# All value projections ahead of the first attention unit, and probability-value products two key steps at a time

**Trace summary.** How to read it: one execution, slowest core, us unless ns; L and a number is a source line. 1 busy time by engine, 2 the same in 40 slices (tenths; PEclk the granted TensorE clock), 3 DMA queues, 4 the chain that set the end, 5 groups by cost and what they waited for, 6 DMA issues and landing times. The chain is left out here.

```text
span 1395.0 us, 23805 instructions
## 1 busy us (share of the span) xinstructions
PE 1165.9 (84%) x6194; PEld 530.8 (38%) x6195; DVE 922.0 (66%) x1743; ACT 672.8 (48%) x1291; POOL 420.4 (30%) x391
## 2 busy tenths in 40 slices
PE   5599989989999998999899899999798839998000
PEld 3023323333332332333233233332496528887000
DVE  4588777877877777687687678783276654444344
ACT  1046656665665666566566567677332202222012
POOL 4313314133141331413224042100121435551775
PEclk9579999999999999999999999999898959999555
DMA  2532240331404124033240403504450015554344
GB/s 93 107 46 49 39 94 17 58 86 23 70 21 84 44 41 93 12 63 78 28 74 14 91 29 46 104 2 138 136 152 31 1 36 146 152 151 118 93 137 134
DMA packets 67754, 102.12 MB, mean 73 GB/s; under 512 B 10592, under 2 KB 57312, under 8 KB 64608
## 3 DMA queue, kind: packets, MB, share of 16 engines
q1 hardware_dynamic: 60768, 82.48, 25.9%
q0 software_dynamic: 6912, 18.88, 5.2%
HBM read 69.61 MB, written 31.46 MB: 72 GB/s over the span
## 5 line engine op out<-in xcount | busy, mean ns | idle before, releaser
L466 DVE TENSOR_REDUCE halfmax<-rowmax_ps 128x1 f32<-128x512 f32 x1024 | 635.3, 682 | 208.5 <-PE rowmax_ps L288 207.9
L431 ACT ACTIVATE probs<-scores_ps 128x512 f32<-128x512 f32 x1024 | 531.4, 608 | 347.5 <-PE scores_ps L299 326.6
L288 PE MATMUL rowmax_ps<-k_st,q_st 96*128 96x512 bf16 x1024 | 403.2, 395 | 33.6 <-DMA q_st<-parts_dram 17.5
L299 PE MATMUL scores_ps<-q_st,k_st 98*128 98x512 bf16 x1024 | 390.8, 385 | 29.8 <-ACT probs L431 19.2
L311 PE MATMUL acc_ps<-probs,v_sb 128*32 128x512 f32 x2048 | 278.0, 615 | 0.1
L299 PEld LDWEIGHTS scores_ps<-q_st,k_st 98*128 98x128 bf16 x1024 | 100.0, 98 | 293.8 <-ACT probs L431 171.8
L288 PEld LDWEIGHTS rowmax_ps<-k_st,q_st 96*128 96x128 bf16 x1024 | 100.7, 98 | 170.3 <-DVE halfmax L466 77.2
L550 POOL TENSOR_TENSOR term_c<-raw,cos_sb 128x512 f32<-128x512 f32 x31 | 39.4, 1269 | 308.2 <-DVE swapped L460 308.2
L1080 POOL DMA_INDIRECT rows<-rows_dram,fetch_ids x80 | 75.8, 948 | 74.2 <-PE rows_t_ps L1105 40.6
L1116 PE MATMUL gate_up_ps<-weights,rows_t 128*128 x320 | 79.1, 391 | 4.5 <-issue 4.5
L255 PE MATMUL misc_ps<-xt_sb,w_sb 128*128 128x512 f32 x128 | 72.4, 693 | 11.2 <-DMA xt_sb<-in_x_t 7.3
(11 more groups left out here) (145 smaller groups left out, 1017.7 us busy)
## 6 DMA issues: line engine op xcount, KB each, us to landing
parts_dram<-part SPq DMA_DIRECT2D x192, 64.0 KB
k_st<-parts_dram SPq DMA_DIRECT2D x96, 128.0 KB, 4.6
q_st<-parts_dram SPq DMA_DIRECT2D x96, 128.0 KB, 7.6
out_dram<-result SPq DMA_DIRECT2D x40, 256.0 KB, 2.2
xt_sb<-in_x_t SPq DMA_DIRECT2D x9, 1024.0 KB, 6.4
weights<-in_gate_up SPq DMA_DIRECT2D x2, 2048.0 KB, 10.1
x_q<-in_x SPq DMA_DIRECT2D x8, 512.0 KB, 5.0
rows_dram<-x SPq DMA_DIRECT2D x8, 512.0 KB, 3.1
```

The source lines that it names most:

```text
L288: nc.tensor.matmul(rowmax_ps[r % BANKS][:, :], q_st[par][0:ROWS, qt // 4, g, qt % 4 * P:(qt % 4 + 1) * P], k_st[par][0:ROWS, g, kh * HALF: ...
L299: nc.tensor.matmul(scores_ps[i % BANKS][:, :], k_st[par][:, g, s % KT * P:(s % KT + 1) * P], q_st[par][:, s // KT, g, :], start=True, stop ...
L431: nc.scalar.activation(probs[vs % 2][:, g, :], scores_ps[(vs * HG + g) % BANKS][:, :], ACT.Exp, scale=SCALE).then_inc(probs_ready, EXP_COUNT)
L466: nc.vector.tensor_reduce(halfmax[:, qt % 4, g, kh:kh + 1], rowmax_ps[r % BANKS][:, :], AX.X, ALU.max, negate=True).then_inc(rowmax_read, 1)
```

**Timings so far.**

| what | value |
|---|---|
| runs | 1404.37, 1399.5, 1396.39 us; median 1399.5 |
| profiled execution, its own time | 1396.91 us |
| its span, granted clock | 1395.0 us, 0.913 |
| PE, PEld busy | 1165.9 us (84%), 530.8 us (38%) |
| DVE, ACT, POOL busy | 922.0 us (66%), 672.8 us (48%), 420.4 us (30%) |

**Reference program.**

```python
# x: (4, 1024, 256); 16 heads of 16; all float32
qkv = (x @ w_qkv).reshape(Bc, Lc, 3, H, HD)
q, k, v = (qkv[:, :, 0], qkv[:, :, 1], qkv[:, :, 2])
q = rope(transpose(q, (0, 2, 1, 3)), Lc); k = rope(transpose(k, (0, 2, 1, 3)), Lc)
v = transpose(v, (0, 2, 1, 3))
att = softmax(einsum('bhqd,bhkd->bhqk', q, k) * scale)
out = einsum('bhqk,bhkd->bhqd', att, v)          # then reshape and @ w_proj
x = layernorm(x + attention(x))
x = layernorm(x + experts(x))                    # 16 experts, the best 2 of each token, and a shared one
```

**Patch.** The value projection is no longer made unit by unit (64 columns of weights, 16 matmuls). It is made once for a batch, for all heads (256 columns), in `CHUNKS` = 4 chunks of two key tiles: four chunks of batch 0 around the first query and key projections, and one chunk in each of the 12 steps of the opening unit for the three other batches, in the score banks, which the opening unit does not use. The results wait in `attn`, in the place that the unit's own output takes later. The input of the other batches is loaded into `probs` buffers. There are four `probs` buffers instead of two, and `values` makes the eight products of two steps in one go, every second step. Some constants of the later stages move to SBUF that becomes free after attention.

```diff
-        w_sb = sb("w_sb", [P, 2, 3 * HG * HD])
+        w_sb = sb("w_sb", [P, 2, 2 * HG * HD])
+        wv_sb = sb("wv_sb", [P, 2, D])
...
-        probs = [sb(f"probs{p}", [P, HG, HALF]) for p in range(2)]
+        probs = [sb(f"probs{p}", [P, HG, HALF]) for p in range(PROBS)]
+        early_x = [probs[p][:, :, :].rearrange("p g n -> p (g n)").rearrange("p (c t) -> p c t", c=2) for p in range(2)]
...
@@ sync
-                    sp.wait_ge(v_ready, u + 3)
+                    sp.wait_ge(qk_ready, u * 2 + 6)
                     load_w(u + 3)
                     if par:
+                        if not this:
+                            sp.wait_ge(v_ready, CHUNKS)
                         load_x((u + 3) // GROUPS % B)
+                        if not this:
+                            sp.wait_ge(v_ready, 2 * CHUNKS)
+                            load_early_x(3)
...
             sp.dma_start(sin_sb[:, :], sin_t).then_inc(consts, 16)
-            sp.wait_ge(v_ready, 1)
+            for c in range(2):
+                load_wv(c)
+            load_early_x(1)
+            load_early_x(2)
+            sp.wait_ge(qk_ready, 2)
             load_w(1)
@@ tensor
-            def project_v(v):
-
-                for t in range(KT):
+            def project_v(i):
+
+                batch, t2 = i // CHUNKS, i % CHUNKS * 2
+                if i % CHUNKS == 0:
+                    if batch == 0:
+                        pe.wait_ge(wv_loaded, 2 * 16)
+                    else:
+                        pe.wait_ge(early_loaded[(batch - 1) % 2], (batch + 1) // 2 * 16)
+                source = xt_sb[:, :, :] if batch == 0 else early_x[(batch - 1) % 2]
+                if i >= BANKS:
+                    pe.wait_ge(v_copied, i - (BANKS - 1))
+                for t in range(2):
                     for c in range(2):
-                        last = nc.tensor.matmul(misc_ps[:, t * HG * HD:(t + 1) * HG * HD], xt_sb[:, c, t * P:(t + 1) * P],
-                                                w_sb[:, c, 2 * HG * HD:3 * HG * HD], start=(c == 0), stop=(c == 1))
+                        last = nc.tensor.matmul(scores_ps[i % BANKS][:, t * D:(t + 1) * D], source[:, c, (t2 + t) * P:(t2 + t + 1) * P],
+                                                wv_sb[:, c, :], start=(c == 0), stop=(c == 1))
                 last.then_inc(v_ready, 1)
...
             def values(v, par, s, first=False):
 
-                step = v * STEPS + s
-                pe.wait_ge(probs_ready, v * (STEPS * HG * EXP_COUNT) + (s * HG + HG) * EXP_COUNT)
+                pe.wait_ge(probs_ready, v * (STEPS * HG * EXP_COUNT) + (s * HG + 2 * HG) * EXP_COUNT)
...
-                for g in range(HG):
-                    last = nc.tensor.matmul(acc_ps[g * VW:(g + 1) * VW, :], v_sb[par][:, s % KT, g, :],
-                                            probs[s % 2][:, g, :], start=(s % KT == 0), stop=(s % KT == KT - 1),
-                                            skip_group_check=True)
-                last.then_inc(pv_done, 1)
+                for t in range(s, s + 2):
+                    for g in range(HG):
+                        last = nc.tensor.matmul(acc_ps[g * VW:(g + 1) * VW, :], v_sb[par][:, t % KT, g, :],
+                                                probs[t % PROBS][:, g, :], start=(t % KT == 0), stop=(t % KT == KT - 1),
+                                                skip_group_check=True)
+                    last.then_inc(pv_done, 1)
...
+                    if opening and s - CUT < (B - 1) * CHUNKS:
+                        project_v(CHUNKS + s - CUT)
                     if this and s == STEPS:
-                        values(u, par, STEPS - 1)
-                    elif exists and vs > 0:
-                        values(v, vpar, vs - 1, first=opening)
+                        values(u, par, STEPS - 2)
+                    elif exists and vs > 0 and vs % 2 == 0:
+                        values(v, vpar, vs - 2, first=opening)
...
-                    if s == CUT + 6 and this and after:
-                        pe.wait_ge(raw_copied, u * 2 + 6)
-                        project_v(u + 2)
...
-            project_v(0)
+            for i in range(BANKS):
+                project_v(i)
@@ scalar
-            def copy_v(v, first=False):
-                act.wait_ge(v_ready, v + 1)
-                if not first:
-                    act.wait_ge(v_placed, v)
-                nc.scalar.copy(v_raw[:, :, :, :].rearrange("p t g d -> p (t g d)"), misc_ps[:, :]).then_inc(v_copied, 1)
+            def copy_v(i):
+                act.wait_ge(v_ready, i + 1)
+                batch, t2 = i // CHUNKS, i % CHUNKS * 2
+                nc.scalar.copy(v_of[:, batch, :, t2:t2 + 2, :].rearrange("p u t c -> p t u c"),
+                               scores_ps[i % BANKS][:, :].rearrange("p (t u c) -> p t u c", t=2, u=GROUPS)).then_inc(v_copied, 1)
...
-                            if g == 0 and (this or vs > 1):
-                                act.wait_ge(pv_done, step - 1)
-                            nc.scalar.activation(probs[vs % 2][:, g, :], scores_ps[(vs * HG + g) % BANKS][:, :], ACT.Exp,
+                            if g == 0 and (this or vs > 3):
+                                act.wait_ge(pv_done, step - 2)
+                            nc.scalar.activation(probs[vs % PROBS][:, g, :], scores_ps[(vs * HG + g) % BANKS][:, :], ACT.Exp,
                                                  scale=SCALE).then_inc(probs_ready, EXP_COUNT)
+                    if not this and s - CUT < (B - 1) * CHUNKS:
+                        copy_v(CHUNKS + s - CUT)
...
```

More of the change, by code:

```diff
@@ L19 @@
 BANKS = 3
+PROBS = 4
+CHUNKS = KT // 2
 EXP_COUNT = 2
@@ L92, in attention @@
         term_s = sb("term_s", [P, HALF])
-        second_c = sb("second_c", [P, HALF])
-        second_s = sb("second_s", [P, HALF])
         roped = sb("roped", [P, 2, HALF])
@@ L97, in attention @@
         part = [sb(f"part{n}", [P, 2, HALF], BF16) for n in range(PARTS)]
-        v_raw = sb("v_raw", [P, KT, HG, HD])
         v_sb = [sb(f"v_sb{p}", [P, KT, HG, VW]) for p in range(2)]
@@ L101, in attention @@
         k_st = [sb(f"k_st{p}", [ROWS + M_ROWS, HG, L], BF16) for p in range(2)]
-        probs = [sb(f"probs{p}", [P, HG, HALF]) for p in range(2)]
+        probs = [sb(f"probs{p}", [P, HG, HALF]) for p in range(PROBS)]
+        early_x = [probs[p][:, :, :].rearrange("p g n -> p (g n)").rearrange("p (c t) -> p c t", c=2) for p in range(2)]
+        second_c, second_s = probs[PROBS - 1][:, 0, :], probs[PROBS - 1][:, 1, :]
         halfmax = sb("halfmax", [P, 4, HG, 2])
@@ L113, in attention @@
         w_loaded = sem("w_loaded")
+        wv_loaded = sem("wv_loaded")
         x_loaded = sem("x_loaded")
+        early_loaded = [sem(f"early_loaded{p}") for p in range(2)]
         qk_ready = sem("qk_ready")
@@ L146, in attention @@
         out_done = sem("out_done")
+        v_of = attn[:, :].rearrange("p (b u t c) -> p b u t c", b=B, u=GROUPS, t=KT)
         block = ctx.enter_context(nc.Block())
@@ L178, in load_w, with load_wv, load_early_x @@
             def load_w(v):
-                sp.dma_start(w_sb[:, :, :], w_units[v % GROUPS].rearrange("(c p) n -> p c n", p=P)).then_inc(w_loaded, 16)
+                sp.dma_start(w_sb[:, :, :], w_units[v % GROUPS, :, 0:2 * HG * HD].rearrange("(c p) n -> p c n", p=P)).then_inc(w_loaded, 16)
+            def load_wv(c):
+                sp.dma_start(wv_sb[:, c, :].rearrange("p (u n) -> p u n", u=GROUPS),
+                             w_units[:, c * P:(c + 1) * P, 2 * HG * HD:3 * HG * HD].rearrange("u p n -> p u n")).then_inc(wv_loaded, 16)
+            def load_early_x(batch):
+                p = (batch - 1) % 2
+                sp.dma_start(early_x[p], x_t[batch].rearrange("(c p) t -> p c t", p=P)).then_inc(early_loaded[p], 16)
             def load_x(batch):
@@ L295, in scores @@
                 i = s * HG + g
+                if first and i == 0:
+                    pe.wait_ge(v_copied, B * CHUNKS)
                 if not (first and i < BANKS):
@@ L318, in unit @@
                 if opening:
-                    pe.wait_ge(v_copied, 1)
+                    pe.wait_ge(raw_copied, 2)
                     project_qk(1, 0, 0)
+                    project_v(3)
                     pe.wait_ge(raw_copied, 3)
                     project_qk(1, 0, 1)
-                    pe.wait_ge(raw_copied, 4)
-                    project_v(1)
                     pe.wait_ge(consts, 3 * 16)
@@ L354, in unit @@
                         project_qk(u + 2, pair_of(u, par), 1)
-                    if s == CUT + 6 and this and after:
-                        pe.wait_ge(raw_copied, u * 2 + 6)
-                        project_v(u + 2)
                     if s == 11 and this:
                         if after:
-                            pe.wait_ge(v_copied, u + 3)
+                            pe.wait_ge(raw_copied, u * 2 + 6)
                         else:
@@ L385, in _ @@
             project_qk(0, 0, 1)
-            pe.wait_ge(raw_copied, 2)
```

(34 more changed lines are left out.)

**After the run.** Run time went down by 1.0%.

The changed kernel took 1385.18 us (median of 4 runs, 1382.72 to 1386.64) beside 1398.72 us before: a ratio of 0.9896, 95% interval 0.9861 to 0.993. It is about 14 us faster, and 40 us short of the 1345 us that were forecast. The profiled execution's span went from 1395.0 to 1384.5 us.

A forecast was written before the change was run, and what follows sets the result against it. The prediction took TensorE to set the pace in the steady units, at 2.84 us a step. It summed 1399.5 - 53 (value projections) - 10 (pairing) + 8 (opening) to about 1345 us, range 1322 to 1372.

The forecast's parts named there:

- the pairing: Steady units: pairing the value products halves the switches, 0.1 us for each of 128 pairs, some 10 us saved.
- Value projections: Steady units: fourteen of 16 value projections leave TensorE's path between steps, about 53 us saved of 60.6 us.
- Opening: Opening unit: added chunks cost about 8 us, with larger loads, less what the two early projections gave back.
- more clock: Opening steps: the fuller TensorE would go from half clock (0.50) to full clock after a short while.
- about 3.1 us a step at the full clock: Opening steps with chunks: TensorE needs 4 x 0.22 + 2.2 us, against VectorE's 2.4 us before.
- partial give-back: Steady units: a double group of about 1.9 us outlasts three row-maximum banks (3 x 0.60 us), briefly idling VectorE.
- The strongest way to a slower time: Half clock in opening (+45 us), delayed loads (10 us), VectorE starved (+26 us): about 1428 us; slower by over 0.5%: 0.04.

**Why the prediction was wrong.**

The prediction said that TensorE sets the pace at 2.84 us a step (from one group of value products to the next), that 53 us of value projections leave that path, that pairing the value products saves some 10 us more, and that the opening costs 8 us: 1345 us. Measured were 1385.18 us (ratio 0.9896, interval 0.9861 to 0.993).

**The main cause: the pairing, booked as a gain of 10 us, is a loss of 42 us.** The changed kernel with only the value products back in single groups took 1343.52 us (ratio to before 0.9607, interval 0.9554 to 0.966), 41.7 us less than the whole change; by the two ratios to the kernel before it is 40 us. The kernel before with the pairing alone took 1425.83 us (ratio 1.0191, interval 1.0134 to 1.0248), 28 us more than the 1397.88 us that it took without. So one half of the change brought 54 us, and the other half took three quarters of it away.

**Value projections, right.** Fourteen of the sixteen were put at 53 us on TensorE's path. With single groups the half unit (eight steps) that held one fell from 28.20 to 24.10 us, 4.1 us for 3.6 us of products (581.10 to 584.72 us in one place of the trace before); 14 x 4.1 is 57 us, a little more than forecast. The other half unit did not move (27.23 and 27.22 us).

**Opening, right in size, but not by the sum that gave it.** Forecast +8 us; the stretch from the first row-maximum product to the first score product went from 28.8 to 38.0 us, +9.2. As expected the fuller TensorE was granted more clock: 0.90 in the window from 50 to 75 us, where it had been 0.50. The forecast of about 3.1 us a step at the full clock was TensorE's own work, 0.9 us of row-maximum products and 2.2 us for a chunk. The steps did take 3.12 us, but a chunk took only 1.73 us to the next product. The rest is a wait that the forecast did not have: VectorE made its four reductions in 2.48 us and stood idle for 0.64 us behind the chunk, 3.12 us together, and TensorE waited 0.35 us in each step for one of the three banks. The four products so took 1.39 us and not 0.9. The same effect as behind the double groups was at work here, and it is luck that the chunk had been put too high by about as much. The first step, still at half the clock, took 5.14 us.

**Pairing, the step that failed.** The prediction saw that a double group of 1.9 us outlasts three banks of 0.60 us, and called it a partial give-back. It compared the group with the banks, but not the stretch behind the group with VectorE's pace. Behind a double group, at the full clock, TensorE can issue a row-maximum product each 0.44 us, VectorE frees a bank each 0.60 us, and only three can be ahead. Eight reductions took 4.88 us without a pause, and 1.08 us passed before the next one could start: 5.96 us for the double step, against 2 x 2.84 us with single groups. VectorE, 0.36 us idle before a typical step of four reductions with single groups, had become the pacemaker, and so each of its small jobs fell on the path. In the changed kernel's trace a row-maximum product stood behind such jobs (the split of the maxima and the normalisation) for 1.27 us, up to 583.45 us; at the same place of a unit single groups lost 0.60 us. A unit took 54.49 us with the pairing and 51.32 us without, 3.2 us more, 13 x 3.2 = 41 us, where the prediction had 8 pairs x -0.1 = -0.8 us. The stretch behind these thirteen units cost 8 us more as well and the one ahead of them 3 us, and the turns of the hardware loop cost about 10 us less.

A shorter reduction shows that VectorE's pace carries the larger part of this, 25 of 42 us by one run each. With the reduction over 256 of 512 columns (the maximum of the other half of the keys left out; 422 ns instead of 681) the double groups ran in 1343.01 us, 42 us less than with the full one. The same cut with single groups brought 17 us (1343.52 to 1326.17). So some 25 us of the gain belong to the double groups alone, and 17 us (1343.01 against 1326.17) of the pairing's cost remain with the short reduction. By the unit it is the same picture: the pairing costs 3.2 us with the full reduction and 1.4 us (51.94 against 50.56) with the short one. What remains fits ScalarE, which reads the three score banks as VectorE reads the three row-maximum banks. With the short reduction the double step is 5.70 us, no shorter than two single ones, with score products at ScalarE's spacing of about 0.5 us, and TensorE waits for ScalarE in almost every half unit (eight steps), 0.68 us in one and 0.86 us in the other, 1.5 us a unit; with single groups such waits are all but absent (two between 150 and 870 us, against 24). The last eight steps of attention have no row-maximum products at all, and there too TensorE waits for a score bank behind a double group (0.31 us at 966.50 us in the changed kernel); they take 20.39 us with double groups and 18.90 us with single ones, with the full or the short reduction alike. That remainder was read from the traces, and not isolated by a run of its own.

The Trainium skill, "PSUM — Partial Sum Buffer", in "Specifications (TRN2)" gives eight banks a partition. By that page the kernel's three score banks, three row-maximum banks, one for the value products and one for projections and turns are all there are, so a deeper row of banks, which might cover a longer burst, isn't to be had here without taking one from another use. No run here shows that limit or tried another split.

**The strongest way to a slower time** that the prediction named had the right mechanism in it: double groups starving VectorE, priced at 0.2 us net each, 26 us in all. The pairing measured 42 us, about 0.33 us for each of 128 pairs. The prediction took it for the unlikely case and kept the opposite sign in its sum.

**What to carry to other kernels.**

When one engine feeds another through a few rotating buffers, a burst of other work must be held against what the buffers cover, and the stretch behind it against the consumer's pace: the double step here is the consumer's work plus its gap (4.88 + 1.08 us), not the producer's work less one switch, and the opening step with its chunk is the same (2.48 + 0.64 us). An average slack (2.4 us of reductions in a step of 2.84 us) is worth only what the buffers can carry over a burst. A change with two parts is best priced and timed as two: here one part was worth 54 us and the other cost about 42 us, and the total of 14 us showed neither.

**What the runs showed of the hardware that was not expected.**

Around each turn of the hardware loop (when it goes back to its start) there is a stall. By window, before the change (span, busy us and count of PE, PEld, DVE, ACT, POOL, then granted clock, DMA share, GB/s):

```profile
545.00:550.00 5.00, 5.00 (x32) 1.69 (x31) 4.20 (x8) 3.28 (x7) 0.00 (x0) 1.00 1.06 128
550.00:555.00 5.00, 1.13 (x6) 0.29 (x3) 2.43 (x5) 0.00 (x0) 0.00 (x0) 0.99 0.45 56
555.00:560.00 5.00, 4.11 (x12) 1.15 (x13) 1.23 (x4) 2.06 (x4) 0.00 (x0) 0.50 0.00 2
```

ScalarE does nothing from 550 to 555 us, TensorE runs dry (1.13 us busy), and behind the pause TensorE's granted clock is 0.50 for the next 5 us. ScalarE copies `acc_sb` once in eight steps; the stretch from its first such copy to the 27th is 13 units long and holds six turns. Less 13 times the plain unit (55.43 us before, 54.49 after), the turns took 39 us before, 28 us in the changed kernel, 38 us with early projections and single groups, and 27 us with the pairing alone: 10 to 12 us less with double groups. Without that the changed kernel's span would have come out level: its units gained 12 us, its opening lost 9 and its last units 3. In the kernel before, the queue that loads instructions moved three packets between 545 and 560 us and one in the 45 us ahead, so ScalarE may be waiting for its instructions there. No run tested it; what holds ScalarE, and why double groups lose less, stays open.
